# Finer units and new issue lists without filler matmuls, in a two-layer decoder on one core

## The chip, the core and the metric

The kernel runs on one core of a Trainium2 chip. The core has five engines with in-order instruction streams that wait for each other on semaphores: TensorE (PE, matrix products and transposes into PSUM), VectorE (DVE), ScalarE (ACT), GpSimd (POOL) and SyncE (SP, which here issues all DMAs). The metric is the time of one execution on the device in microseconds; lower is better.

## The reference

The input x is 2 x 512 x 128 in float32, with a context of 2 x 77 x 128. Two post-norm decoder layers of three sublayers each work on it:

```python
x = _layernorm(x + _L0_attn_ref(x, ...))      # LN, 8 heads of 8, l2-normed q and k, causal softmax
x = _layernorm(x + _L0_xattn_ref(x, ctx, ctx, projection))   # exp features (32), linear attention
x = _layernorm(x + _L0_ffn_ref(x, ...))       # gate, up, down of 352, operands quantised to FP4 in blocks of 16
x = _layernorm(x + _L1_attn_ref(x, ...))      # one head of 128; its own residual and layer norm inside
x = _layernorm(x + _L1_xattn_ref(x, ctx, ctx, ...))          # 16 heads of 8, rope, band mask of 64
x = _layernorm(x + _L1_ffn_ref(x, ...))       # router, 8 experts of 128x128, top 1
```

`fp4_quant_dequant` takes the largest magnitude of each block of 16, scales the block by it to 6, rounds to the grid 0, 0.5, 1, 1.5, 2, 3, 4, 6 and scales back.

## The kernel before

The two batches (b = 0, 1) are two independent chains of the same units. Rows of x lie on the 128 partitions, in T = 4 tiles of 128 rows for each batch. A unit such as `quant`, `gate` or `self_s2` is a function of b on each engine that takes part in it; all the parts of a unit talk through semaphores. "quant:0" below is unit quant of batch 0.

What each engine does in which order is written out by hand: `MERGES` holds one string for each engine, and `order` reads it. A character 0 or 1 takes the next unit of that batch's list (`PRE + CHAIN`), "a" the next unit of the causal attention of layer 0, "p" the next unit of preparing weights. `run` then issues, for an engine, the functions that it has. So an engine that waits in one unit keeps everything behind it in its string waiting.

```python
def order(merge):
    rest = {"a": [("att", n) for n in range(len(ALL))] + [("flush", 0)], "p": [(u, 0) for u in PREP]}
    rest.update({str(b): [(u, b) for u in PRE + CHAIN] for b in range(B)})
    ahead = {c: iter(units) for c, units in rest.items()}
    return [next(ahead[c]) for c in merge]
...
            for unit, b in ORDERS[engine]:
                if unit in steps:
                    steps[unit](b)
```

The stages of a batch, in the order of `CHAIN`:

- Attention of layer 0: 32 steps n over batch, head group, key tile and pair of heads. `scores(n)` on PE (bf16), exp on ACT, causal mask on POOL (L376), `weigh(n)` on PE (float32 exp by padded V). `att(n)` on PE is scores(n) and then weigh(n - LAG) with LAG = 2.
- `out_T`, `out_n`, `out_p`: transposes, division by the softmax sum, output product, first layer norm.
- `perf_T`, `perf_q`, `perf_o`: linear attention with the context; `perf_o` on DVE divides, adds the residual and takes the norm's statistics.
- `quant`: FP4 of the input of the FFN on DVE, nine operations one after the other (`quantise`, L686 to L705). `quant_T`, `gate`, `up`: transposes and products on PE, silu on ACT.
- `h0` to `h3`: on DVE, for each tile, silu(gate) * up (L832) and the block scales (L686 to L688); POOL scales (L390). `q0` to `q3`: rounding on DVE (L692 to L694), subtraction and scaling back on POOL (L399, L402). h2 and h3 wait until POOL has finished q0 and q1. `hT0` to `hT3` and `d0` to `d3`: transposes and the down product on PE; norm3 on DVE in unit d3.
- `self_T`, `self_qk`, `self_s0` to `self_s4`, `self_h`: attention of layer 1; `self_s` on DVE takes the row maximum of 128x512 scores (nmx, L858). `norm4_end`: the inner layer norm's scaling, with gamma and beta.
- `x_T` to `x_p`: cross attention of layer 1 (the row maxima and differences of DVE in x_s0 and x_s1, L912 and L915).
- `moe_T`, `moe_l`, `moe_c`: router; `y0` to `y3`: for each tile all 8 experts on PE, weighted sums on DVE and ACT, added up on POOL (L415, L417, L420). `norm7` and the output.

Each layer norm takes its reciprocal root on POOL (veps L360, rstd L363, unit `rstd_of`); DVE then computes nbias (L670) and scales two of the four tiles (L681), ACT the other two (L453). All matrix products go through `mm` (L985), transposes through `turn` (L992). `settle` makes DVE wait for its own instruction before the next. `fill` (L987) issues products of the identity whose results nobody reads: 13 in qkv:0, 9 in perf_o:0, 6 in quant_T:0, 13 in up:0, 4 in d3:0, 6 in d3:1, 6 in x_s0:0, 6 in x_s0:1.

Of the kernel before, what the change touches and what calls it, by code (L numbers as in the profile page):

```python
# [103 lines left out]
def build(nc, x, consts, watt, wmid, wexp, ebias, wgu, wdn, rows, out):  # L104
# [3 lines left out]
    with ExitStack() as ctx:  # L108
# [531 lines left out]
        def _(dve):  # L640
# [55 lines left out]
            def quantise(src, dst, p, nblk):  # L696
# [114 lines left out]
            def perf_o(b):  # L811
# [9 lines left out]
                settle(last)  # L821
                norm(b, 2, lambda t: HS[0][b][:, t, :])

            def quant(b):
# [605 lines left out]
```

## Time and profile before

| | |
|---|---|
| median of 2 runs | 219.53 us (218.6 and 220.46) |
| the profiled execution | 221.06 us, span 219.3 us |
| granted TensorE clock, mean | 0.866 of full speed |
| busy in the span: PE / DVE / ACT / POOL | 168.0 / 154.5 / 100.0 / 83.3 us |
| DMA | 3.98 MB, nearly all in the first 15 us and at the end |

The span runs from the first to the last instruction that the profiler saw. A granted clock of 1.0 is 2.4 GHz, 0.5 is 1.2 GHz. Busy time of PE is modelled, and neighbouring products overlap in it.

### The profile page before, as it was taken

What the parts mean: (1) busy time and instruction counts of PE and PEld (TensorE: products, weight loads), DVE (VectorE), ACT (ScalarE), POOL (GpSimd) and SP (SyncE); (2) the same over time, 40 slices, a digit from 0 to 9 for tenths busy, and PEclk for the clock granted to TensorE, in tenths of its full rate; (3) what the DMA queues carried; (4) which work ended last, traced back from release to release, by engine and by line L of the source; (5) the groups of instructions that cost most, each with busy time, mean ns of one, the idle gap of its engine ahead of it and who ended that gap; (6) DMA issues with size and microseconds to landing.
All of it is one profiled execution on the core that took longest, in us unless ns stands there. A gap on an engine that the chain in (4) does not pass through costs nothing.

```text
span 219.3 us, 2854 instructions
## 1 busy us (share of the span) xinstructions
PE 168.0 (77%) x876; PEld 90.0 (41%) x876; DVE 154.5 (70%) x529; ACT 100.0 (46%) x239; POOL 83.3 (38%) x146
## 2 busy tenths in 40 slices
PE   0483899889999967983796599669848799889910
PEld 0441342344443624540574356434425546535400
DVE  2758997889844369697699657687697556567971
ACT  2434789793857341360460325133416308354531
POOL 1502343632435050205567666417022220064882
PEclk9998599999999995699699658955997859999975
DMA  5940000000000000000000000000000000000011
GB/s 170 296 132 1 0 3 1 0 3 0 0 0 6 0 0 0 0 3 0 0 0 0 1 1 0 3 0 0 0 0 3 1 0 0 0 3 0 0 48 48
DMA packets 3025, 3.98 MB, mean 18 GB/s; under 512 B 169, under 2 KB 2602, under 8 KB 2883
## 3 DMA queue, kind: packets, MB, share of 16 engines
q1 hardware_dynamic: 3011, 3.80, 5.8%
q8 instruction: 7, 0.11, 0.2%
q14 instruction: 7, 0.06, 0.1%
HBM read 3.28 MB, written 0.52 MB: 17 GB/s over the span
## 4 chain that ended last, share of the span: by engine, by line
PE 40%; DVE 33%; POOL 11%; ACT 8%; issue 4%; DMA 1%; POOLq 1%; ACTq 0%
PE PS L985 31%; PE PS L992 7%; POOL rstd L363 4%; DVE stats L660 3%; DVE even L693 2%; PE PS L1035 2%; DVE odd L290 2%; DVE hq L694 2%; DVE mv L663 2%; POOL odd L415 2%; DVE ha L686 1%; DMA xbuf<-x_dram 1%; ACT odd L444 1%; POOL hq L399 1%; DVE mxx L912 1%
## 5 line engine op out<-in xcount | busy, mean ns | idle before, releaser
L376 POOL TENSOR_SCALAR_AFFINE_SELECT PR<-PR 128x256 f32<-128x256 f32 x32 | 16.0, 504 | 29.8 <-ACT PR L511 29.6
L360 POOL TENSOR_SCALAR veps<-mv 128x4 f32<-128x4 f32 x14 | 3.2, 228 | 60.2 <-DVE mv L663 60.2
L985 PE MATMUL PS<-PR,odd 128*32 128x512 f32 (+3 forms) x128 | 24.0, 459 | 1.4 <-POOL PR L376 1.1
L511 ACT ACTIVATE PR<-PS 128x1024 f32<-128x1024 f32 (+3 forms) x32 | 21.6, 704 | 4.5 <-PE PS L985 4.5
L444 ACT ACTIVATE even<-PS 128x384 f32<-128x384 f32 (+4 forms) x24 | 11.5, 496 | 15.9 <-PE PS L992 14.6
L985 PE MATMUL PS<-identb 128*128 128x512 bf16 x63 | 18.3, 436 | 0.6 <-POOL rstd L363 0.4
L985 PE MATMUL PS<-we,xtbuf 128*128 128x512 f32 x32 | 16.3, 591 | 0.0
L363 POOL TENSOR_TENSOR rstd<-veps,mhalf 128x4 f32<-128x4 f32 x14 | 14.5, 1038 | 1.2
L992 PE MATMUL PS<-cst,even 128*90 128x128 f32 (+1 forms) x56 | 10.7, 334 | 4.9 <-ACT even L593 3.5
L992 PE MATMUL PS<-cst,xbuf 128*128 128x128 f32 x28 | 7.4, 353 | 8.4 <-DVE xbuf L681 7.2
L444 ACT ACTIVATE odd<-PS 128x64 f32<-128x64 f32 (+4 forms) x20 | 9.3, 506 | 9.4 <-PE PS L1035 4.8
L985 PE MATMUL PS<-wguT,xtbuf 128*128 128x352 f32 x32 | 12.2, 535 | 1.7 <-ACT even L554 1.0
L985 PE MATMUL PS<-xtbuf,odd 128*128 128x512 f32 x16 | 12.7, 913 | 0.9 <-ACT odd L444 0.9
L670 DVE SCALAR_TENSOR_TENSOR nbias<-mv,rstd 128x4 f32<-128x4 f32 x12 | 4.4, 369 | 11.3 <-POOL rstd L363 11.3
L444 ACT ACTIVATE odd<-PS,ow 128x128 f32<-128x128 f32 x32 | 9.1, 369 | 7.2 <-PE PS L985 5.6
L985 PE MATMUL PS<-odd 64*128 64x512 bf16 (+3 forms) x64 | 10.7, 330 | 2.0 <-ACT odd L444 1.2
L453 ACT ACTIVATE xbuf<-PS,nbias,rstd 128x128 f32<-128x128 f32 x12 | 4.6, 454 | 16.0 <-DVE nbias L670 16.0
L444 ACT ACTIVATE xtbuf<-PS 128x512 f32<-128x512 f32 (+1 forms) x8 | 4.3, 538 | 14.9 <-PE PS L992 14.8
L992 PEld LDWEIGHTS PS<-cst,even 128*90 128x90 f32 (+1 forms) x56 | 7.5, 158 | 8.5 <-ACT even L593 4.5
L992 PE MATMUL PS<-cst,odd 128*128 128x128 f32 (+1 forms) x32 | 5.1, 297 | 7.4 <-DVE odd L681 7.4
L390 POOL TENSOR_TENSOR even<-even,hr 128x352 f32<-128x352 f32 x8 | 6.3, 785 | 11.9 <-DVE hr L688 11.9
L399 POOL TENSOR_TENSOR hq<-hq,even 128x352 f32<-128x352 f32 x8 | 7.5, 932 | 8.7 <-DVE hq L694 8.7
(196 smaller groups left out, 396.1 us busy)
## 6 DMA issues: line engine op xcount, KB each, us to landing
wm<-wmid_dram SPq DMA_DIRECT2D x1, 1075.0 KB, 9.4
xbuf<-x_dram SPq DMA_DIRECT2D x2, 256.0 KB, 4.0
we<-wexp_dram SPq DMA_DIRECT2D x1, 512.0 KB, 11.7
out_dram<-hbuf SPq DMA_DIRECT2D x2, 256.0 KB, 2.3
wg<-wgu_dram SPq DMA_DIRECT2D x1, 352.0 KB
ebf<-ebias_dram SPq DMA_DIRECT2D x1, 260.0 KB
cst<-consts_dram SPq DMA_DIRECT2D x1, 217.5 KB, 3.4
wd<-wdn_dram SPq DMA_DIRECT2D x1, 176.0 KB, 10.9
```

What stands on the lines that cost most here:

```text
L290: last = copy(dst, part[i][b][:, t, hs, :].unsqueeze(2).broadcast_to([P, 4, len(at), DH0]))
L363: nc.gpsimd.tensor_tensor(out=rstd[b][:, k, :], in0=veps[b][:, k, :], in1=mhalf[:, :], op=ALU.pow).then_inc(rstd_ready[b], 1)
L376: nc.gpsimd.affine_select(out=p, in_=p, pattern=[[0, 2], [1, P]], compare_op=ALU.is_ge, fill=0.0, base=0, channel_multiplier=-1).then_inc( ...
L390: nc.gpsimd.tensor_tensor(out=blocks(hn[b][:, t % 2, :]), in0=blocks(HF[b][:, t, :]), in1=scale(hr, b, t), op=ALU.mult).then_inc(n_ready[b ...
L399: nc.gpsimd.tensor_tensor(out=hq[b][:, t % 2, :], in0=hq[b][:, t % 2, :], in1=hm[b][:, t % 2, :], op=ALU.subtract).then_inc(fp4_ready[b], 1)
L444: return nc.scalar.activation(dst, src, ACT.Copy, scale=scale)
L453: nc.scalar.activation(dst[b][:, t, :], src(t), ACT.Identity, bias=nbias[b][:, k, t:t + 1], scale=rstd[b][:, k, t:t + 1]).then_inc(ready[t ...
L511: nc.scalar.activation(PR[:, n % SLOTS, :, 0:w], PS[:, 2 * (n % 2):2 * (n % 2) + 2, 0:w], ACT.Exp, scale=8.0).then_inc(exp_done, 1)
L660: last = nc.vector.bn_stats(stats[b][:, k, t, :], src(t))
L670: STT(out=nbias[b][:, k, :], in0=mv[b][:, k, :, 0], scalar=-1.0, in1=rstd[b][:, k, :], op0=ALU.mult, op1=ALU.mult).then_inc(norm_ready[b], 1)
L985: return nc.tensor.matmul(out_, lhsT, rhs, start=start, stop=stop, skip_group_check=True)
L992: return nc.tensor.transpose(out_, in_, ident[0:in_.shape[0], 0:in_.shape[0]])
```

## The change

The 63 products of `fill` are gone, with `fill` itself and LAG. PE's `att` is now scores(n) alone and `weigh` a unit of its own, for which the strings have a character "w"; each string has 242 characters in place of 182, and all four are new. Several units are divided, so that a string can put another batch's work between the parts:

- perf_o on DVE: `perf_a` (division and residual) and `perf_o` (statistics).
- quant on DVE: `quant_a` (block scales), `quant_b` (scaling and rounding) and `quant` (the last two operations), with buffers of its own for each batch.
- h0 to h3 on DVE: `h` (the product) and `s0` to `s3` (the block scales).
- statistics of norm3: in d0 to d3, tile by tile, and not all in d3; those of norm7 in `n0` to `n3`.
- self_h: `self_a` and `self_h`; norm4_end: `norm4_a` (which no longer waits for the reciprocal root), `norm4_b` and `norm4_end`.

```diff
-LAG = 2
@@ order
-    rest = {"a": [("att", n) for n in range(len(ALL))] + [("flush", 0)], "p": [(u, 0) for u in PREP]}
+    rest = {"a": [("att", n) for n in range(len(ALL))] + [("flush", 0)], "p": [(u, 0) for u in PREP],
+            "w": [("weigh", n) for n in range(len(ALL))]}
@@ DVE
+            def mark(at, ins):
+                n_order[0] += 1
+                ins.then_inc(dve_order, 1)
+                at[:] = [n_order[0]]
...
-            def perf_o(b):
+            def perf_a(b):
...
-                settle(last)
+                mark(done[b]["perf"], last)
+
+            def perf_o(b):
+                dve.wait_ge(dve_order, done[b]["perf"][0])
                 norm(b, 2, lambda t: HS[0][b][:, t, :])
...
+            def quant_a(b):
+                wait_x(dve, b, 2)
+                mark(done[b]["quant"], block_scale(X[2][b][:, :, :].rearrange("p t (n k) -> p (t n) k", k=BLK),
+                                                   xa[b][:, :], xs[b][:, :], xr[b][:, :]))
+
+            def quant_b(b):
+                dve.wait_ge(dve_order, done[b]["quant"][0])
+                settle(TT(out=xblk(xn[b]), in0=X[2][b][:, :, :].rearrange("p t (n k) -> p (t n) k", k=BLK), in1=over(xr[b][:, :]), op=ALU.mult))
+                mark(done[b]["quant"], round_fp4(xn[b][:, :], xm[b][:, :], xg[b][:, :]))
+
             def quant(b):
...
+                dve.wait_ge(dve_order, done[b]["quant"][0])
+                settle(TT(out=xg[b][:, :], in0=xg[b][:, :], in1=xm[b][:, :], op=ALU.subtract))
+                TT(out=XQ[b][:, :, :].rearrange("p t (n k) -> p (t n) k", k=BLK), in0=xblk(xg[b]), in1=over(xs[b][:, :]),
+                   op=ALU.mult).then_inc(xq_ready[b], 1)
...
+            def norm4_a(b):
+                dve.wait_ge(var_ready[b], 5)
+                for t in range(T):
+                    last = STT(out=G4[b][:, t, :], in0=HS[1][b][:, t, :], scalar=mv[b][:, 4, t, 0:1], in1=WM("gamma"), op0=ALU.subtract, op1=ALU.mult)
+                mark(done[b]["norm4"], last)
@@ PE
-            def fill(o, n, start=False):
-                for _ in range(n):
-                    mm(o, identb[:, :], identb[:, :].unsqueeze(1).broadcast_to([P, o.shape[-1] // P, P]), start=start)
...
-            def att(n):
-                scores(n)
-                if n >= LAG:
-                    weigh(n - LAG)
```

The new strings, read out for the stretches that matter below. PE, first stretch: qk_T0:0, scores 0 to 2, weigh 0 and 1, scores 3, qk_T1:0, scores 4 and 5, weigh 2, xn_T:1, weigh 3, scores 6 and 7, qkv:1, weigh 4 (before: scores 0 to 2, weigh 0, qk_T1:0, scores 3, weigh 1, scores 4, weigh 2, xn_T:1, scores 5, weigh 3, scores 6, weigh 4, qkv:1). PE, FFN: quant_T:0 gate:0 up:0 quant_T:1 gate:1 up:1 hT0:0 (before: quant_T:0 gate:0 up:0 hT0:0 quant_T:1 gate:1 up:1).

```
DVE before: quant:0 perf_o:1 norm2_end:1 quant:1 h0:0 h1:0 q0:0 h2:0 q1:0 h3:0 q2:0 q3:0 h0:1 h1:1 q0:1 d3:0 h2:1 norm3_end:0 q1:1
DVE after:  quant_a:0 quant_b:0 perf_a:1 perf_o:1 quant:0 norm2_end:1 quant_a:1 quant_b:1 h0:0 quant:1 s0:0 h1:0 s1:0 q0:0 h2:0 s2:0
            q1:0 h0:1 h3:0 s0:1 s3:0 q2:0 d0:0 q3:0 h1:1 s1:1 q0:1 d1:0 h2:1 d2:0 d3:0 s2:1 norm3_end:0 q1:1
DVE before: norm3_end:1 norm4_end:0 self_qk:1 norm5_end:0 self_s0:1 self_s1:1 self_s2:1 x_q:0 self_s3:1 self_s4:1 self_h:1 x_s0:0 x_s1:0 norm4_end:1 norm5_end:1
DVE after:  norm3_end:1 norm4_a:0 norm4_b:0 self_qk:1 norm4_end:0 self_s0:1 self_s1:1 self_s2:1 self_s3:1 norm5_end:0 self_s4:1 self_a:1 self_h:1
            x_q:0 norm4_a:1 norm4_b:1 norm4_end:1 x_s0:0 norm5_end:1 x_s1:0
PE before:  x_o1:1 x_oB:1 y0:0 x_oT:1 x_p:1 y1:0 y2:0 moe_T:1 moe_l:1 y0:1 y3:0 y1:1 y2:1 y3:1
PE after:   x_o1:1 moe_T:0 x_oB:1 moe_l:0 x_oT:1 x_p:1 y0:0 y1:0 moe_T:1 y2:0 moe_l:1 y0:1 y3:0 y1:1 y2:1 y3:1
POOL before: y1:1 norm7:0 y2:1 y3:1 norm7:1        POOL after: y1:1 y2:1 y3:1 norm7:0 norm7:1
```

## Rows read from the trace of the kernel before

**Rows 1.** The page's head, busy us of engines, and its chain that ended last.

```profile
span 219.3 us, 2854 instructions
...
PE 168.0 (77%) x876; PEld 90.0 (41%) x876; DVE 154.5 (70%) x529; ACT 100.0 (46%) x239; POOL 83.3 (38%) x146
...
PE 40%; DVE 33%; POOL 11%; ACT 8%; issue 4%; DMA 1%; POOLq 1%; ACTq 0%
```

**Rows 2.** Stretches: start:end, length, busy us of each engine, granted clock, DMA.

```profile
82.00:124.50 42.50, 30.91 (x123) 18.93 (x124) 35.00 (x92) 14.38 (x22) 16.51 (x21) 0.82 0.00 1
124.50:188.00 63.50, 52.59 (x285) 31.50 (x284) 42.38 (x147) 24.54 (x57) 20.94 (x25) 0.77 0.00 1
```

**Rows 3.** Costliest groups of the page: the products of the identity.

```profile
L985 PE MATMUL PS<-identb 128*128 128x512 bf16 x63 | 18.3, 436 | 0.6 <-POOL rstd L363 0.4
```

**Rows 4.** Timeline of PE, FFN: start us, length, line, tiles, idle before.

```profile
88.35 2.77 PE L985 MATMUL PS<-identb 128*128 128x512 bf16 x6
90.91 3.11 PE L985 MATMUL PS<-wguT,xtbuf 128*128 128x352 f32 x8
...
97.48 2.32 PE L985 MATMUL PS<-identb 128*128 128x512 bf16 x10
...
104.58 0.55 PE L992 MATMUL PS<-cst,PR 128*128 128x128 f32 x3 [3.76 <-POOL PR L402]
...
106.26 6.41 PE L985 MATMUL PS<-wguT,xtbuf 128*128 128x352 f32 x16 [0.69 <-ACT xtbuf L444]
```

**Rows 5.** Timeline of PE, start: transposes xn_T:0, qk_T0:0, qk_T1:0, xn_T:1.

```profile
7.43 1.09 PE L992 MATMUL PS<-cst,odd 128*128 128x128 f32 x4 [7.43 <-DVE odd L681]
...
18.72 1.07 PE L1035 MATMUL PS<-identb,odd 128*128 128x128 bf16 x16 [2.92 <-DVE odd L290]
...
25.05 1.89 PE L1035 MATMUL PS<-identb,odd 128*128 128x128 bf16 x16
...
29.26 0.66 PE L992 MATMUL PS<-cst,odd 128*128 128x128 f32 x4
```

**Rows 6.** Timeline of DVE, FFN: quant:0, perf_o:1, norm2_end:1, scales of h2:0, norm3_end:0.

```profile
82.27 0.69 DVE L686 TENSOR_REDUCE qa<-xbuf 128x32 f32<-128x512 f32 x1 [0.43 <-ACT xbuf L453]
...
86.70 0.69 DVE L705 TENSOR_TENSOR even<-qt,qs 128x512 f32<-128x512 f32 x1
...
89.97 0.38 DVE L663 BATCH_NORM_AGGREGATE mv<-stats 128x2 f32<-128x6 f32 x4
91.82 0.16 DVE L670 SCALAR_TENSOR_TENSOR nbias<-mv,rstd 128x4 f32<-128x4 f32 x1 [1.47 <-POOL rstd L363]
...
104.56 0.52 DVE L686 TENSOR_REDUCE ha<-even 128x22 f32<-128x352 f32 x1 [1.47 <-POOL PR L402]
...
121.94 0.74 DVE L670 SCALAR_TENSOR_TENSOR nbias<-mv,rstd 128x4 f32<-128x4 f32 x1 [0.26 <-POOL rstd L363]
```

**Rows 7.** Timeline of PE: self_s0:0, x_o of batch 1, the last two expert products.

```profile
127.83 2.07 PE L985 MATMUL PS<-xtbuf,odd 128*128 128x512 f32 x2 [0.47 <-ACT odd L444]
...
185.41 1.35 PE L985 MATMUL PS<-even,Vblk 90*32 90x128 f32 x32
...
207.00 1.02 PE L985 MATMUL PS<-we,xtbuf 128*128 128x512 f32 x2
...
208.08 1.02 PE L985 MATMUL PS<-we,xtbuf 128*128 128x512 f32 x2
```

**Rows 8.** Timeline of DVE: norm5_end:0, and the end of self_h:1.

```profile
148.35 1.22 DVE L670 SCALAR_TENSOR_TENSOR nbias<-mv,rstd 128x4 f32<-128x4 f32 x1 [0.66 <-POOL rstd L363]
...
160.69 0.38 DVE L663 BATCH_NORM_AGGREGATE mv<-stats 128x2 f32<-128x6 f32 x4
```

**Rows 9.** Timeline of POOL, tail: the reciprocal root of norm7:0.

```profile
208.30 0.23 POOL L360 TENSOR_SCALAR veps<-mv 128x4 f32<-128x4 f32 x1
208.61 1.04 POOL L363 TENSOR_TENSOR rstd<-veps,mhalf 128x4 f32<-128x4 f32 x1
```

More of the change, by code:

```diff
@@ L204, in build @@
         qn, qm, qt = sb("qn", [P, 512]), sb("qm", [P, 512]), sb("qt", [P, 512])
+        xsmall = each("xsmall", [P, 3, 32])
+        xa, xs, xr = ([m[:, i, :] for m in xsmall] for i in range(3))
+        xn = [m.rearrange("p a r -> p (a r)")[:, 0:S] for m in even["hn"]]
+        xm = [m.rearrange("p a r -> p (a r)")[:, 0:S] for m in even["hm"]]
+        xg = [m.rearrange("p t r -> p (t r)")[:, 0:S] for m in even["SG"]]
         ha, hs, hr = sb("ha", [P, NBH]), each("hs", [P, 2, NBH]), each("hr", [P, 2, NBH])
@@ L654, in newton, with norm, aggregate @@
                 return STT(out=out, in0=t[1], scalar=1.5, in1=y, op0=ALU.add, op1=ALU.mult)
-            def norm(b, k, src, wait=None):
+            def mark(at, ins):
+                n_order[0] += 1
+                ins.then_inc(dve_order, 1)
+                at[:] = [n_order[0]]
+            done = {b: {u: [0] for u in ("quant", "self", "norm4", "perf")} for b in range(B)}
+            def norm(b, k, src):
                 for t in range(T):
-                    if wait:
-                        wait(t)
                     last = nc.vector.bn_stats(stats[b][:, k, t, :], src(t))
                 settle(last)
+                aggregate(b, k)
+            def aggregate(b, k):
                 for t in range(T):
@@ L844, in q, with stats3, unit, stats7 @@
                 return unit
-            def norm3(b):
-                norm(b, 3, sub2(b), lambda t: dve.wait_ge(down_ps[b], t + 1))
+            def stats3(t):
+                def unit(b):
+                    dve.wait_ge(down_ps[b], t + 1)
+                    last = nc.vector.bn_stats(stats[b][:, 3, t, :], sub2(b)(t))
+                    if t == T - 1:
+                        settle(last)
+                        aggregate(b, 3)
+                return unit
+            def stats7(t):
+                def unit(b):
+                    dve.wait_ge(yb_ready[b], t + 1)
+                    last = nc.vector.bn_stats(stats[b][:, 7, t, :], HS[3][b][:, t, :])
+                    if t == T - 1:
+                        settle(last)
+                        aggregate(b, 7)
+                return unit
             def self_qk(b):
@@ L1061, in weigh @@
                 last.then_inc(pv_done, 1)
-            def att(n):
-                scores(n)
-                if n >= LAG:
-                    weigh(n - LAG)
-            def flush(_):
-                for n in range(len(ALL) - LAG, len(ALL)):
-                    weigh(n)
             def prep_a(_):
@@ L1185, in up @@
                     ffn_mm(b, t, 1).then_inc(up_ps[b], 1)
-                if b == 0:
-                    for n in range(2):
-                        fill(bank(1, 2), 5)
-                        pe.wait_ge(h_done[b], n + 1)
-                    fill(bank(1, 2), 3)
             def hT(t):
@@ L1342, in expert @@
                 return unit
-            run("pe", {"xn_T": xn_T, "qkv": qkv, "qk_T0": qk_T(0), "qk_T1": qk_T(1), "att": att, "flush": flush, "prep_a": prep_a, "prep_b": prep_b,
+            run("pe", {"xn_T": xn_T, "qkv": qkv, "qk_T0": qk_T(0), "qk_T1": qk_T(1), "att": scores, "weigh": weigh, "prep_a": prep_a, "prep_b": prep_b,
                  "prep_c0": lambda _: prep_c(0), "prep_c1": lambda _: prep_c(1), "prep_d": prep_d, "out_T": out_T,
```

76 lines of the change are left out of this document (31 added, 45 removed), and 6 rows, old and new, of the table CHAIN.

## The prediction

> **What bounds the kernel now.** I read the head of the page first: in a span of 219.3 us TensorE (PE) is busy for 168.0 and VectorE (DVE) for 154.5, so neither is full, and the chain that ended last is 40% PE, 33% DVE, 11% POOL [rows 1]. That is a chain of latencies through two batches which share the engines. Then the view by stretches: from 82 to 188 us, where both batches go through the FFN, the self attention and the cross attention, DVE is idle for 7.5 of 42.5 and 21.1 of 63.5 us, and the granted clock averages 0.82 and 0.77 [rows 2]. With two levels, 1.0 and 0.5, that makes 15.3 + 29.2 = 44.5 us at 1.2 GHz. Last, PE's and DVE's timelines: which wait ends last at each stage. After 188 us PE runs one expert product behind the other, every 1.08 us, to 209.1 us [rows 7], and 10.2 us of POOL, DVE and output DMA follow.
>
> **The unread matmuls.** There are 63 of them, 18.3 us of busy PE [rows 3]. Where do they lie? The 13 of up:0 run from 97.48 to 100.8, and then PE waits for POOL until 104.58 all the same [rows 4]; six of the other seven places are of this kind. One is not: the six of quant_T:0 last to 91.1 us and hold gate:0 until 90.91, although its transposes ended at 88.6 and their copy some 0.6 us later [rows 4]. That is about 1.7 us, but DVE, after a quant:1 as long as quant:0 (82.27 to 87.4 [rows 6]), comes to h0:0 only at 98.0, so nothing is late by it today. Direct worth of taking them out: 0. If quant:1 no longer covered it, up to 1.7 us would come back; the new list does put h0:0 ahead of the last part of quant:1, and that is counted below.
>
> What they do to the clock is another matter. Four transposes take 1.09 us at 7.43 and 0.66 at 29.26; sixteen take 1.07 us at 18.72, behind 13 unread matmuls, and 1.89 at 25.05 [rows 5]. So the clock was low at the start (whatever the granted clock says there), high behind the unread matmuls, low again at 25. Without them the transposes of qk_T0:0 cost 1.89 - 1.07 = 0.8 us more, on the path. Later falls (six low stretches from 82 to 188 us) come with unread matmuls in place, most of them after waits of PE of 2 to 4 us, and I expect them at about the same stages.
>
> **Attention part (to 77 us): 0.9 us later.** The split of att and weigh lets PE's list place a product anywhere. Batch 1's start hangs on parts0:1 on DVE, which hangs on qkv:1 on PE, and that comes 0.6 us later: +0.8 from the low clock, w1 now stands ahead of qk_T1:0, ScalarE has att:1 and norm0_end:1 ahead of its parts1:0, but w4 now follows qkv:1. One small product (0.3 us) is left for the stretch after 46 us, in which PE hardly waits. Sum 0.9. Bounds: 0, if PE's waits of 0.7, 0.7 and 0.3 us at 40 to 45 us take it all up; 2.7, if the ScalarE queue (late by 2.9 us for parts1:0) is passed on whole.
>
> **FFN (82 to 122 us): 1.5 us earlier.** DVE waits five times here, 5.4 us in all, among them 1.47 us for POOL's reciprocal root (ends at 91.82) and 1.47 for POOL's quantiser (ends at 104.56, and again 4.6 us later) [rows 6]. The divided lists put the last two operations of quant:0 (2 x 0.69) into the first and h0:1 with s0:1 (about 1.5) into the last of these. The second stays: only h2:0 stands between q0:0 and s2:0. A new wait comes: quant:0 now ends behind perf_a:1 and perf_o:1, 3 us later, so quant_T:0, gate:0 (at the low clock) and the first product of up:0 are late, and h0:0, which stands ahead of quant:1 on DVE, waits some 1.3 us; queued behind it are quant:1 and so all of batch 1's FFN. 5.4 becomes 3.9. Batch 1's gate and up, now at 106.26 to 112.7 behind hT0:0 [rows 4], come about 6 us sooner, which lets h0:1 fill that wait and no more. With the 0.9 us from above the third norm of batch 0 (nbias, 121.94 [rows 6]) comes at 121.3.
>
> **Self and cross attention (122 to 187 us).** Here the lists differ most. Today DVE does norm5_end:0 at 148.35 [rows 8], ahead of batch 1's score maxima, and PE puts x_T:0 and x_q:0 between batch 1's scores. The new lists let batch 1 finish its four scores first. Batch 0's norm5_end then waits for the fourth maximum: at the low clock (a score product takes 1.7 to 2.1 us there [rows 7]) it comes at 155.7, and batch 0's cross attention is about 4 us later; batch 1's self_h, which ends at 161.07 [rows 8], ends at 159.7, and its norm4 and norm5 no longer stand behind both x_s of batch 0, so it enters its cross attention 3.4 us sooner (norm5_end:1 at 167 in place of 170.5). Since batch 1 is the one that comes last, I follow it: x_s0:1, x_s1:1 and the transposes end so that x_o1:1 is done at 182.9 where it is 186.76 now [rows 7]: -3.8 us, the clock as today. The other end is that the clock rises some 3 us sooner in both self attentions, because fewer waits lie between their products than today (0.47 us ahead of the product at 127.83 [rows 7]): then x_o1:1 ends at 178.1, -8.6 us.
>
> **Experts and tail.** From x_o1:1 to PE's last product the new order has 4.4 us of moe_T:0, x_oB:1, moe_l:0, x_oT:1 and x_p:1 with their copies, 8 experts of 2.15 us, and 2 us for moe_T:1 and moe_l:1: 23.6, against 22.3 now. PE ends at 206.5 or 201.7, against 209.1. In the tail POOL's norm7:0 (0.23 + 1.04 us and their gaps, 1.33 [rows 9]) now stands behind y3:1. That frees the last two sums, 1.2 us, but norm7:1 waits for norm7:0 on POOL, 0.55 us; net 0.65 earlier. Both outputs then leave within 1.3 us of each other on SP's queue; one takes 2.3 us now, and I count nothing, or up to 1 us if they share bandwidth.
>
> Other edits (marks in place of waits, norm statistics taken tile by tile, norm4_a ahead of the reciprocal root, buffers of its own for quant): under 0.3 us each, or behind another wait (norm3_end:1 stands ahead of norm4_a:0 in the list and waits for the same POOL queue). 0.
>
> **The sum.** Between 2.6 + 0.65 = 3.3 and 7.4 + 0.65 = 8.0 us less; I take 5.2, a little nearer to the end with today's clock, since that is what rows show. The profiled execution took 221.06 us with its span of 219.3; it lies 1.5 above the median of the two runs, 219.53. 219.3 - 5.2 = 214.1 of span, 215.8 for such an execution, 214.3 on the scale of the median. The forecast case is 211.5 to 216.5.
>
> **The rivals.** A: batch 0's delay eats the gain. If its x_p:0 and expert sums, 4 us late, become what y0:0 waits for, PE's experts start at 188 to 189 as now, and only tail and start are left: -0.65 + 0.9, or 219.5; with half of it, 217. For it: DVE still has x_oB:1, moe_l:0 and moe_c:0 in one row with POOL's root between. Against: today y0:0 is held by its place behind x_oB:1, not by batch 0. Chance 0.26, 216.5 to 221.
>
> B, the slower one: the clock does not come back in the sparse stretches. In 82 to 188 us PE is busy for 30.9 + 52.6 us [rows 2]; about 12 are unread matmuls, 34 of the rest already run low, so some 37 us of work run at the full clock today, with 50 unread matmuls ahead of or among them. All of it at half adds 37 us to PE; PE holds 40% of the chain [rows 1], so 15 us, 229; with two thirds of it 224. It decides from 13 us of such work (13 x 0.4 = 5.2, the forecast's gain), and it is slower than now by over 2% from about 24. Places: gate:0 and up:0, the hT and d units, x_s:0. Against it: the longest full stretches, scores and experts, are dense by themselves. The Trainium skill ("TensorE: Matmul & The Clock Gate", Part 1) holds the throttled state to be the default, which activity releases; by that rule taking 63 matmuls out gives B's time and not mine. The rows of the first 27 us agree with it in kind [rows 5]. Chance 0.10.
>
> C: the clock holds, as the lists assume, and does so without help. 44.5 us at half with PE busy in 38 of them would lose 19, times 0.4 is 7.6: 206.7. Nothing in the trace speaks for it. Chance 0.04.
>
> **How the numbers follow.** Forecast 0.60. A change within 2% (215.1 to 223.9 us) is about what a measurement of this kernel can't tell from none. Faster by more: about three quarters of the forecast case, and C: 0.49. Same: the rest of the forecast and A, 0.42. Slower: most of B, 0.09. The range leaves out C and part of the forecast's good end below, and B with the worst of A above: 209 to 221.
>
> **What would show it.** Right: sixteen transposes of qk_T0:0 at about 1.9 us; a wait of DVE ahead of h0:0; quant_T:1 and gate:1 done before hT0:0; norm5_end:0 behind the fourth nmx of batch 1; x_o1:1 before 184; two outputs close together at the end. Wrong: over 60 us at the low clock between 82 and 188 (B), y0:0 with a wait on batch 0's router ahead of it (A), an attention part that ends 3 us late, or DVE waits of 3 us and more at a unit that a new list puts too early, which I looked for only at the places named.

## The result

The changed kernel is slower: 229.53 us (median of 11 runs, 227.39 to 230.31) against 220.2 us (10 runs), a ratio of 1.0418 with a 95% interval of 1.0368 to 1.0467. The prediction, 214.3 us in a range of 209 to 221, missed by sign and by range; what came is the slower side that rival B named. The profiled execution after took 228.15 us. Of new_hot_pool, one of the kernels below, the two slower of the four executions (218.61 and 218.66 us, granted clock 0.906 and 0.913) are not in its ratio; the median of all four is 215.6 us.

The page's head of the changed kernel: the span, busy us of the engines, and the chain that ended last.

```profile
span 226.4 us, 2727 instructions
...
PE 157.8 (70%) x813; PEld 90.2 (40%) x813; DVE 156.4 (69%) x529; ACT 100.7 (44%) x239; POOL 88.1 (39%) x146
...
PE 46%; DVE 33%; POOL 8%; ACT 7%; issue 4%; DMA 1%; POOLq 0%; ACTq 0%
```

Beside [rows 1]: 18.3 us of unread matmuls are gone, yet PE is busy for only 10.2 us less, and its share of the chain has risen from 40 to 46%. What is left on PE has become slower, by about 8 us (an estimate from these two rows, as busy times are modelled). The two stretches of [rows 2] show why (start:end, length, busy us of PE, PEld, DVE, ACT and POOL, granted clock, DMA):

```profile
82.00:124.50 42.50, 25.67 (x96) 18.50 (x95) 33.82 (x88) 12.79 (x18) 17.47 (x21) 0.70 0.00 0
124.50:188.00 63.50, 46.43 (x216) 29.83 (x217) 42.80 (x142) 22.73 (x53) 20.85 (x25) 0.66 0.00 1
```

By the arithmetic of the prediction, (1 - granted clock) x 2 x length, that is 25.5 + 43.2 = 68.7 us at 1.2 GHz, where the kernel before had 44.5. Next PE's timeline (start us, length, line, operation, tiles, count, idle before): qk_T0:0, qk_T0:1, perf_o:0, quant_T:0, gate and up of batch 0, quant_T:1, gate and up of batch 1, hT0:0, d0:0, x_o of batch 1, x_p:1 and the first experts, the last one.

```profile
18.46 1.89 PE L1088 MATMUL PS<-identb,odd 128*128 128x128 bf16 x16 [6.41 <-DVE odd L299]
...
41.35 1.29 PE L1088 MATMUL PS<-identb,odd 128*128 128x128 bf16 x16 [1.88 <-DVE odd L299]
...
74.62 1.15 PE L1045 MATMUL PS<-KVZ,even 32*128 32x129 f32 x8
...
89.24 1.12 PE L1048 MATMUL PS<-cst,even 128*128 128x128 f32 x4 [4.28 <-DVE even L860]
91.73 7.42 PE L1045 MATMUL PS<-wguT,xtbuf 128*128 128x352 f32 x16 [1.37 <-ACT xtbuf L453]
99.32 0.66 PE L1048 MATMUL PS<-cst,even 128*128 128x128 f32 x4 [0.17 <-DVE even L860]
100.66 5.00 PE L1045 MATMUL PS<-wguT,xtbuf 128*128 128x352 f32 x16 [0.69 <-ACT xtbuf L453]
105.50 0.49 PE L1048 MATMUL PS<-cst,PR 128*128 128x128 f32 x3
...
110.59 1.49 PE L1045 MATMUL PS<-wdT,even 128*128 128x128 f32 x6
...
188.43 1.94 PE L1045 MATMUL PS<-even,Vblk 90*32 90x128 f32 x32
...
194.96 0.71 PE L1045 MATMUL PS<-wm,even 128*128 128x128 f32 x4 [0.47 <-ACT even L453]
195.51 0.50 PE L1045 MATMUL PS<-ebp,onesb 65*128 65x512 bf16 x1
195.80 1.91 PE L1045 MATMUL PS<-we,xtbuf 128*128 128x512 f32 x2
197.94 1.58 PE L1045 MATMUL PS<-we,xtbuf 128*128 128x512 f32 x2
...
215.79 1.02 PE L1045 MATMUL PS<-we,xtbuf 128*128 128x512 f32 x2
```

The same 16 products of gate and up take 7.42 us for batch 0, behind a wait of 4.28 us in which PE had nothing, and 5.00 us for batch 1 right after. The six products of d0:0 take 1.49 us, those of the kernel before 0.83 (at 113.34). The first experts take 1.91 and 1.58 us, the last 1.02. The order, on the other hand, is as the strings say: quant_T:1 and gate:1 are done before hT0:0.

DVE in the changed kernel, the rows that answer to [rows 6, 8]: h0:0, norm3:0, norm4_a:0, norm5_end:0 and norm5_end:1.

```profile
97.41 0.52 DVE L866 TENSOR_TENSOR even<-even,PS 128x352 f32<-128x352 f32 x1 [2.52 <-PE PS L1045]
...
123.60 0.74 DVE L687 SCALAR_TENSOR_TENSOR nbias<-mv,rstd 128x4 f32<-128x4 f32 x1 [0.52 <-POOL rstd L372]
...
146.57 3.15 DVE L937 SCALAR_TENSOR_TENSOR odd<-hbuf,mv,wm 128x128 f32<-128x128 f32 x4
...
157.81 0.15 DVE L687 SCALAR_TENSOR_TENSOR nbias<-mv,rstd 128x4 f32<-128x4 f32 x1
...
169.55 0.15 DVE L687 SCALAR_TENSOR_TENSOR nbias<-mv,rstd 128x4 f32<-128x4 f32 x1
```

Norm3:0 comes 1.7 us later than before, norm5_end:1 0.3 us sooner (169.84 before), the last x_o ends 3.6 us later (190.37 against 186.76 [rows 7]), and PE's last product 7.7 us later (216.81 against 209.1). So the 1.7 us by which norm3:0 is late are made up by norm5_end:1, and the loss arises behind it: 3.9 us in batch 1's cross attention, 4.1 from there to PE's end.

### The profile page after: what moved, and what is told of

It reads as the page before. It is cut to its first block, busy times and chain, and to the rows that moved or that the text cites. A ratio compares the mean times of both kernels' runs of the same rounds, so it can differ in the third digit from the quotient of the medians.

```text
span 226.4 us, 2727 instructions
## 1 busy us (share of the span) xinstructions
PE 157.8 (70%) x813; PEld 90.2 (40%) x813; DVE 156.4 (69%) x529; ACT 100.7 (44%) x239; POOL 88.1 (39%) x146
## 4 chain that ended last, share of the span: by engine, by line
PE 46%; DVE 33%; POOL 8%; ACT 7%; issue 4%; DMA 1%; POOLq 0%; ACTq 0%
PE PS L1045 35%; PE PS L1048 9%; POOL rstd L372 3%; DVE hbuf L1029 3%; PE PS L1088 2%; DVE stats L674 2%; ACT odd L453 1%; DVE even L710 1%; DVE odd L299 1%; DVE mv L680 1%; DMA xbuf<-x_dram 1%; DVE mxx L975 1%; POOL hq L408 1%; DVE hq L711 1%; DVE ha L703 1%
## 5 line engine op out<-in xcount | busy, mean ns | idle before, releaser
L385 POOL TENSOR_SCALAR_AFFINE_SELECT PR<-PR 128x256 f32<-128x256 f32 x32 | 17.8, 564 | 22.1 <-ACT PR L520 21.9
L453 ACT ACTIVATE even<-PS 128x384 f32<-128x384 f32 (+4 forms) x24 | 11.7, 495 | 26.0 <-PE PS L1048 24.2
L1045 PE MATMUL PS<-PR,odd 128*32 128x512 f32 (+3 forms) x128 | 21.2, 493 | 0.6 <-POOL PR L385 0.6
L1048 PE MATMUL PS<-cst,even 128*90 128x128 f32 (+1 forms) x56 | 12.0, 364 | 8.7 <-DVE even L860 4.4
L1045 PE MATMUL PS<-we,xtbuf 128*128 128x512 f32 x32 | 17.8, 639 | 0.0
L1045 PE MATMUL PS<-xtbuf,odd 128*128 128x512 f32 x16 | 11.3, 829 | 0.9 <-ACT odd L453 0.9
L1045 PE MATMUL PS<-odd 64*128 64x512 bf16 (+3 forms) x64 | 9.5, 340 | 3.1 <-ACT PR L520 1.8
L1088 PE MATMUL PS<-identb,odd 128*128 128x128 bf16 x64 | 5.7, 259 | 8.3 <-DVE odd L299 8.3
L1048 PE MATMUL PS<-cst,PR 128*128 128x128 f32 x24 | 5.2, 338 | 8.8 <-POOL PR L411 8.8
L1048 PEld LDWEIGHTS PS<-cst,xbuf 128*128 128x128 f32 x28 | 4.4, 174 | 16.9 <-DVE xbuf L698 12.4
L299 POOL COPY odd<-odd 128x96 bf16<-128x96 bf16 x16 | 7.0, 476 | 9.4 <-DVE odd L750 9.4
```

Of the source, the lines that this page charges most:

```text
L299: last = copy(dst, part[i][b][:, t, hs, :].unsqueeze(2).broadcast_to([P, 4, len(at), DH0]))
L385: nc.gpsimd.affine_select(out=p, in_=p, pattern=[[0, 2], [1, P]], compare_op=ALU.is_ge, fill=0.0, base=0, channel_multiplier=-1).then_inc( ...
L453: return nc.scalar.activation(dst, src, ACT.Copy, scale=scale)
L1045: return nc.tensor.matmul(out_, lhsT, rhs, start=start, stop=stop, skip_group_check=True)
L1048: return nc.tensor.transpose(out_, in_, ident[0:in_.shape[0], 0:in_.shape[0]])
L1088: last = nc.tensor.transpose(qk_bank(b, c)[:, pair, t * P:(t + 1) * P], src, identb[:, :])
```

## The experiments

The theory: without the 63 unread matmuls the clock stays low for longer, and that is the whole loss. The rival: the new lists or the divided units are bad by themselves. The experiments give ratios to the kernel before, on the same chip. The table collects them with the trace's marks: us at 1.2 GHz between 82 and 188 us as above, the nbias on DVE of norm2_end:0 (where the FFN begins), norm3:0 and norm5_end:1, and the first expert product on PE (which the new list has behind x_p:1, the old one ahead of x_oT:1, so that this last mark compares only kernels with the same list). Each row of marks is one execution.

| kernel | ratio, 95% interval | low clock | norm2_end:0 | norm3:0 | norm5_end:1 | experts |
|---|---|---|---|---|---|---|
| before | 1 | 44.5 | 81.16 | 121.94 | 169.84 | 188.18 |
| after | 1.0418 (1.0368 to 1.0467) | 68.7 | 80.34 | 123.60 | 169.55 | 195.80 |
| old_nofill | 1.0198 (1.0077 to 1.0319) | 54.7 | 83.74 | 124.53 | 171.97 | 192.27 |
| new_oldfill | 0.9991 (0.994 to 1.0043) | 44.5 | 80.46 | 122.35 | 166.54 | 187.67 |
| new_hot | 0.9735 (0.9653 to 0.9816) | 3.4 | 80.12 | 119.83 | 160.85 | 181.55 |
| new_pool | 1.0467 (1.0365 to 1.057) | 67.8 | 81.62 | 125.77 | 171.85 | 198.14 |
| old_hot | 1.0104 (1.0012 to 1.0196) | 29.7 | 80.47 | 121.07 | 166.75 | 189.16 |
| old_hot2 | 0.986 (0.9807 to 0.9913) | 20.8 | 83.86 | 124.47 | 169.25 | 188.31 |
| hot_ffn | 1.0328 (1.0252 to 1.0404) | 44.0 | 80.15 | 119.86 | 165.13 | 190.80 |
| hot_selfx | 1.0204 (1.014 to 1.0268) | 42.9 | 81.06 | 124.65 | 169.18 | 189.87 |
| hot_nostart | 0.9844 (0.973 to 0.9957) | 7.2 | 79.78 | 119.48 | 160.49 | 181.18 |
| new_hot_pool | 0.9593 (0.9493 to 0.9692) | 3.4 | 80.28 | 121.40 | 161.16 | 181.86 |
| new_hotter | 0.9691 (0.9647 to 0.9735) | 3.4 | 79.23 | 118.96 | 159.03 | 179.72 |
| new_b0_hot | 1.0148 (1.0067 to 1.0229) | 24.2 | 80.38 | 124.36 | 171.18 | 196.28 |
| new_b0_hot2 | 1.014 (1.0088 to 1.0193) | 24.1 | 80.38 | 120.08 | 168.88 | 193.67 |

The traces of old_hot2 (220.88 us), new_b0_hot (228.58) and new_b0_hot2 (226.07) are of executions 1 to 2% above the median of their kernel (218.69, 223.93 and 222.05), those of hot_ffn (221.51) and hot_nostart (213.6) of executions nearly 2% below it (225.0 and 217.39).

### Lists or clock: old_nofill, new_oldfill, new_hot

old_nofill removes from the kernel before every `fill` and the waits that belong to it. new_oldfill and new_hot give `fill` back to the changed kernel, new_oldfill with 50 unread matmuls in the old places (the 13 of up:0 have none in the new list), new_hot with 122. An example of each:

```diff
--- old_nofill
                 last.then_inc(xT_ps[b], 1)
-                if b == 0:
-                    fill(bank(0, 3), 6)
--- new_hot, in hT(t)
                     last.then_inc(hqT_ps[b], 1)
+                    if (b, t) == (0, 0):
+                        pe.wait_ge(h_done[0], 2)
+                        fill(bank(0, 1), 14)
```

> The kernel before without its 63 unread products and the waits that go with them; units and lists as before. Clock theory (the loss of the change is TensorE's clock): low stretches between 82 and 188 us grow from 44.5 to 60 us or more, ratio to the kernel before 1.015 to 1.03. List theory (the loss is in the order of the new lists): the unread products lie in PE's waits, so ratio 0.995 to 1.005.

> The changed kernel with unread products only where the kernel before had them (13 behind qkv:0, 9 behind perf_o:0, 6 behind quant_T:0, 4 behind hT0:1 for d3:0, 6 behind d3:1, 6 behind each x_s; none behind up:0, where the new list goes straight on). Clock theory: part of the clock comes back, ratio 0.99 to 1.02, and the products behind quant_T:0 hold gate:0 up by 1 us or more because DVE has nothing left to cover it. List theory: 1.03 or more, as the change itself.

> The changed kernel with unread products of the identity put into nearly every wait of PE that its own trace shows over 1 us (13 behind qkv:0, 10 and 14 behind perf_o, 3 behind quant_T:0, 14 behind hT0:0 and d0:0, 10 behind hT0:1, 7 behind d1:1, 10 behind d3:1, 5 behind self_s3:1, 8 behind x_q:0, 9 behind x_s0:0, 5 behind x_p:0). Clock theory: under 25 us at the low clock from 82 us to the last expert, and the time that was forecast for the change, ratio 0.965 to 0.985. List theory: the clock comes back but the order still holds batch 0 up, ratio 1.02 or more.

The ratios of all three lie where the theory put them; the low clock of old_nofill, 54.7 us, stayed under the 60 that it named. Taking the 63 unread matmuls out costs the old lists 2.0% (4.35 us of 219.58; 0.8 to 3.2%), taking the 50 out of the new ones, from new_oldfill to after, 4.3% (9.4 us). The new lists are worth 0.1% with unread matmuls in the old places, so they are not bad by themselves, and not good either. With 122 unread matmuls in nearly every wait of PE over 1 us the same lists are 2.65% faster than the kernel before. So taking them out costs the new lists about twice what it costs the old ones.

The count of us at the low clock gives no price for this. In the fixed stretch it grows by 10.2 us for the 4.35 and by 24.2 for the 9.4, 0.43 and 0.39 us of time each; from 75 us to the end of the span it is 16 and 30 us (by windows of 1 us), or 0.27 and 0.31; from after to new_hot 65.3 us less bring 15.0 us, 0.23. The marks show what decides: the stage. In old_nofill 2.6 us of the loss are there at norm2_end:0, ahead of the stretch. From norm2_end:0 to norm3:0 the old lists take 40.8 us at a granted clock of 0.82 (before), 40.8 at 0.70 (old_nofill) and 40.6 at 0.92 (old_hot): there, in these traces, the clock costs them nothing. The new lists take 39.7 at 0.96 (new_hot), 41.9 at 0.73 (new_oldfill) and 43.3 at 0.70. The largest part of what the changed kernel loses against new_oldfill, 5.1 us, lies between norm5_end:1 and the first expert.

The stretches of old_nofill, new_oldfill and new_hot, in this order:

```profile
82.00:124.50 42.50, 28.16 (x98) 17.61 (x98) 33.50 (x94) 15.54 (x24) 17.34 (x25) 0.70 0.00 0
124.50:188.00 63.50, 45.78 (x232) 29.86 (x232) 45.08 (x152) 24.22 (x56) 21.69 (x26) 0.77 0.00 1
```

```profile
82.00:124.50 42.50, 27.70 (x109) 19.31 (x109) 35.05 (x92) 13.44 (x20) 17.43 (x21) 0.73 0.00 1
124.50:188.00 63.50, 50.92 (x289) 31.26 (x290) 45.51 (x158) 24.68 (x58) 21.13 (x25) 0.83 0.00 1
```

```profile
82.00:124.50 42.50, 33.93 (x159) 19.61 (x158) 35.89 (x93) 14.55 (x22) 19.14 (x23) 0.96 0.00 1
124.50:188.00 63.50, 52.73 (x329) 30.25 (x330) 50.45 (x172) 25.95 (x64) 22.41 (x28) 1.00 0.00 1
```

In new_hot gate and up of batch 0 take 5.00 us in place of 7.42, and DVE comes to h0:0 without a wait (in the changed kernel it waits 2.52 us there). PE and DVE of new_hot:

```profile
91.50 5.00 PE L1045 MATMUL PS<-wguT,xtbuf 128*128 128x352 f32 x16 [1.18 <-ACT xtbuf L453]
```

```profile
93.97 0.69 DVE L711 SCALAR_TENSOR_TENSOR even<-even 128x512 f32<-128x512 f32 x1
94.76 0.52 DVE L866 TENSOR_TENSOR even<-even,PS 128x352 f32<-128x352 f32 x1
```

### A wait of DVE for POOL: new_pool

norm4_a:0 takes 3.15 us beside two additions of POOL in self_T:1. new_pool moves these behind norm4_end:0 in POOL's list.

```diff
+move("pool", ("self_T", 1), ("norm4_end", 0))
```

> The changed kernel with one unit moved in POOL's list: self_T:1 (two additions of 128x512) behind norm4_end:0 and not ahead of it. In the changed kernel's trace norm4_a:0 on DVE takes 3.15 us beside these additions where it needs 1.13. If that is part of the loss: norm4_a:0 at 1.1 to 1.3 us and 1.5 to 2 us less in all, ratio to the kernel before 1.033 (the change itself: 1.042). If the 2 us are swallowed by the wait for self_qk:1 that follows on DVE: 1.040 to 1.044.

Nothing was won (1.0467, interval 1.0365 to 1.057): at the low clock the 2 us are no part of the loss. norm4_a:0 takes 1.13 us in this trace, and behind norm4_b:0 the copy in self_qk:1 now waits 1.75 us for PE, where the changed kernel has no wait. What the 2 us are at the high clock comes below.

### The old lists at a higher clock: old_hot, old_hot2

```diff
--- old_hot, in up(b)
-                    fill(bank(1, 2), 3)
+                    fill(bank(1, 2), 15)
--- old_hot2 on top of it, in x_o(half)
+                        if b == 0:
+                            fill(PS[:, BASE[b] + 2, :], 7)
```

> The kernel before, its old lists and its places of unread matmuls, with more of them where PE still waits: 15 in place of 3 at the end of up:0, 14 for 4 in d3:0, 10 for 6 in d3:1, 14 for 6 in x_s0:0; fewer where they hold up work: 3 for 6 in quant_T:0 and in x_s0:1. If the low clock is what costs, whatever the lists: taking the 63 out of the old lists added 17 us of low clock (44.4 to 61.4 us from 75 us to the end) for 4.4 us of time, 0.26 us per us, and the dense ones of new_hot took 75 us of low clock from the new lists for 15.6 us, 0.21 per us. With the low clock down from 44 to about 5 us that is 8 to 10 us: ratio 0.955 to 0.963, better than new_hot's 0.9735, and the divided lists are then worth nothing, or less, at the full clock. If the divided lists are what gains once the clock is high: the stretches fall to the full clock here too, but the ratio stays at 0.985 to 1.00.

> old_hot with more unread matmuls where its clock still fell, in batch 1's cross attention (low for 17 us from 168.5 to 189.5): 7 behind x_o1:0, 4 behind x_oT:0, 9 for 3 in x_s0:1. It tells what the old lists are worth at a clock as high as new_hot's. From norm5_end:1 to the first expert the kernel before takes 18.1 us (169.84 to 187.96), old_hot 22.1 (166.75 to 188.8). If the divided lists are worth something of their own at the full clock: 4 us less than old_hot, a ratio of 0.99, still 1.5% or more above new_hot's 0.9735. If the clock is everything and the lists nothing: 0.978 or less.

old_hot took neither expectation: its low clock came down to 29.7 us only, and what was left lay for the most part from 168.5 to 189.5 us, in batch 1's cross attention; there it lost more than the 3.1 us that it had won by norm5_end:1. So 14.8 us less of low clock than in the kernel before brought it no time. old_hot2 covers that place and comes to 0.986, 0.4% better than its first expectation and above new_hot by 1.3%. As 20.8 us of low clock are left in its trace, this doesn't tell what the lists alone are worth at an equal clock.

### Where the low clock costs: hot_ffn, hot_selfx, hot_nostart

```diff
--- hot_ffn, against new_hot (and so on: none at the start, none from d1:1 on)
-                    if (b, t) == (1, 3):
-                        fill(bank(0, 3), 5)
--- hot_selfx, against new_hot (and so on: none ahead of d1:1)
-                fill(bank(0, 2), (10, 14)[b])
```

> The changed kernel with unread matmuls in the FFN alone (65: 10 and 14 in perf_o, 3 in quant_T:0, 14 in hT0:0, 10 in hT0:1, 14 in d0:0), none at the start, in self or cross attention. If the clock acts where it is high and no further: of the 15.6 us between the changed kernel and new_hot, 3.8 come before norm3:0 (123.60 to 119.83), the rest behind it; so 4 us less than the changed kernel's 1.042, a ratio of 1.022 to 1.028, with low stretches from 125 us on as in the changed kernel (about 50 us). If a clock once raised stays up through the denser self attention: 10 us less, 0.99 to 1.00, with under 25 us low from 125 us on.

> The changed kernel with unread matmuls only from d1:1 on (44: 7 in d1:1, 10 in d3:1, 5 in self_s3:1, 8 in x_q:0, 9 in x_s0:0, 5 in x_p:0). If the loss is local: 10 to 11 us less than the changed kernel, 0.99 to 0.995, with the FFN as slow as in the changed kernel (norm3:0 at 123.6). If the early ones are needed to bring the clock up for what follows: the first 20 us of the self attention stay low, and the ratio is 1.005 to 1.02.

> new_hot without the 13 unread matmuls of qkv:0. If they still do at the start what they did in the kernel before (sixteen transposes in 1.07 us in place of 1.89): 0.8 us later, ratio 0.977. If they do not any more, as in the profiled execution of new_hot, in which those transposes took 1.89 us: 0.9735 as new_hot, or a little less, since they stand in PE's queue ahead of qk_T0:0.

The stretches of hot_ffn, then of hot_selfx:

```profile
82.00:124.50 42.50, 33.88 (x159) 19.82 (x159) 35.88 (x93) 14.56 (x22) 19.13 (x23) 0.96 0.00 1
124.50:188.00 63.50, 46.74 (x251) 31.11 (x251) 43.20 (x140) 22.69 (x52) 19.52 (x23) 0.68 0.00 1
```

```profile
82.00:124.50 42.50, 26.56 (x97) 18.57 (x95) 33.54 (x86) 12.81 (x18) 16.58 (x20) 0.69 0.00 0
124.50:188.00 63.50, 53.35 (x311) 31.35 (x311) 45.21 (x150) 25.35 (x58) 21.98 (x27) 0.87 0.00 1
```

In hot_ffn the clock is local: norm3:0 is as early as in new_hot, and from 133.5 us on, in a wait of PE of 3.22 us, the clock falls and is low for most of the stretch:

```profile
134.59 0.87 PE L1052 MATMUL PS<-cst,PR 128*128 128x128 f32 x3 [3.22 <-POOL PR L411]
```

By its ratio it wins 0.9% against the changed kernel, less than the 1.4 to 2.0% expected. But its executions lie between 221.51 and 225.72 us, and the traced one, the lowest, is 2.7% better than the changed kernel (221.51 of 218.32 is 1.0146), so the size of this part stays open. hot_selfx wins 2.1%, not the 4.7 to 5.2% of "local": low stretches from 125 to 135.5 and from 148.5 to 156 us remained, in the self attention, where new_hot keeps the full clock; that is the second expectation, at the upper end of its ratios. hot_ffn, with the early unread matmuls, has the full clock from 125 to 133 us, so these help the clock of the next stage, if not for long. Both together, hot_nostart, win 5.7% by the ratios, where the sum is 3.0%; with the spread of hot_ffn and of hot_nostart itself (213.6 to 218.9 us) that surplus is not shown. The traced executions compare like this: with 44.5 us of low clock new_oldfill took 219.74 us (1.0007 of the kernel before on its chip), with 44.0 hot_ffn took 1.0146, and there nearly all of it lies in self and cross attention; the count of us alone is no measure.

The 13 matmuls at the start stay undecided: 0.9844 and 0.9735 have intervals that overlap.

### The best version: new_hot_pool, new_hotter

new_hot_pool is new_hot with the move of new_pool; new_hotter has some 20 unread matmuls more, for instance:

```diff
-                        fill(bank(0, 1), 14)
+                        fill(bank(0, 1), 16)
```

> new_hot with self_T:1 on POOL moved behind norm4_end:0, so that its two additions no longer run beside norm4_a:0 on DVE, whose four operations took 3.14 us there and 1.13 elsewhere. If those 2 us are on the path once the clock is high: ratio 0.964. If something else comes as late, as in the kernel without unread matmuls, where the same move gave nothing: 0.972 to 0.978.

> new_hot_pool with some 20 more unread matmuls in the waits of PE that are left (17 for 14 in perf_o:1, 5 for 3 in quant_T:0, 16 for 14 in hT0:0 and d0:0, 12 for 10 in hT0:1, 11 for 7 in d1:1, 13 for 10 in d3:1, 12 for 9 in x_s0:0). Executions of new_hot_pool lay at 210 to 213 us with a granted clock of 0.951 and at 218.6 with 0.906 to 0.913. If the spread is the clock's, falling in some executions at the waits that are left: the executions come together at 210 to 214 us, 0.955 to 0.97, with a clock over 0.94. If more unread matmuls hold up what stands behind them on PE: 0.97 to 0.99 at the same high clock, and PE's waits behind them gone.

At the high clock the move shortens its stage. norm4_a:0 in new_hot_pool is short again:

```profile
141.91 1.13 DVE L945 SCALAR_TENSOR_TENSOR odd<-hbuf,mv,wm 128x128 f32<-128x128 f32 x4
```

and from norm3:0 to the first expert it takes 60.5 us, new_hot 61.7: 1.3 of the 2 us arrive. That the whole time falls by as much is not shown: the two intervals overlap (0.9593 and 0.9735), and the traced spans are 210.9 and 210.5 us. The spread of new_hot_pool was the clock's, as far as new_hotter tells: its six executions lie between 210.39 and 212.25 us with granted clocks of 0.944 to 0.958, and its ratio is 0.9691 (0.9647 to 0.9735), 3.1% faster than the kernel before.

### The order of the batches: new_b0_hot, new_b0_hot2

Rival A: batch 0's late entry into its cross attention costs. Both kernels put the first units of batch 0's cross attention back between batch 1's scores, new_b0_hot in new_hot_pool, new_b0_hot2 in new_hotter without the 8 unread matmuls of x_q:0. From x_s0:0 on batch 0 keeps the new places, behind norm4_b:1. The moves on DVE and PE:

```diff
+move('dve', ('norm5_end', 0), ('self_s0', 1))
+move('pe', ('x_T', 0), ('self_s1', 1))
+move('pe', ('x_q', 0), ('self_s2', 1))
+move('dve', ('x_q', 0), ('self_s3', 1))
+move('pe', ('x_qT', 0), ('self_s3', 1))
```

with norm5_end:0, x_T:0 and x_qT:0 moved likewise on ACT.

> new_hot_pool with batch 0's norm5_end, x_T, x_q and x_qT moved back between batch 1's scores, as the kernel before has them. If batch 0's late entry into its cross attention costs time (rival A of the prediction): 1 to 2 us less than new_hot_pool. If batch 1 sets the end: norm5_end:1 comes 1 to 2 us later, and the ratio is 0.005 to 0.01 above new_hot_pool's.

> new_hotter with batch 0's norm5_end, x_T, x_q and x_qT moved back between batch 1's scores, as the kernel before has them, and without the 8 unread matmuls of x_q:0, which in new_b0_hot came to stand ahead of batch 1's fourth score. If batch 0's late entry into its cross attention costs time (rival A of the prediction): 1 to 2 us less than new_hotter, ratio 0.96 to 0.965. If batch 1 sets the end, as the forecast had it, with 3.4 to 3.8 us for entering sooner: norm5_end:1 comes 3 to 4 us later than in new_hotter, ratio 0.983 to 0.988. If new_b0_hot's 12 us were the order's and not the 8 matmuls': above 1.00.

Both are at 1.014 to 1.015, so the 8 unread matmuls were not the point. This mixed order costs 4.5% against new_hotter, the third expectation of new_b0_hot2 and more than the forecast's mechanism alone had. PE in new_b0_hot2: x_T:0 and batch 1's third and fourth score; then DVE: batch 1's first maximum, norm5_end:0, and the other three maxima.

```profile
149.15 0.73 PE L1068 MATMUL PS<-cst,xbuf 128*128 128x128 f32 x2 [2.77 <-DVE xbuf L714]
149.67 1.92 PE L1061 MATMUL PS<-xtbuf,odd 128*128 128x512 f32 x2
...
154.11 2.08 PE L1061 MATMUL PS<-xtbuf,odd 128*128 128x512 f32 x2
```

```profile
145.33 0.69 DVE L927 TENSOR_REDUCE nmx<-PS 128x1 f32<-128x512 f32 x1 [0.21 <-PE PS L1061]
146.59 1.22 DVE L703 SCALAR_TENSOR_TENSOR nbias<-mv,rstd 128x4 f32<-128x4 f32 x1 [0.56 <-POOL rstd L388]
147.73 1.62 DVE L714 TENSOR_SCALAR xbuf<-hbuf,mv,rstd 128x128 f32<-128x128 f32 x2
149.27 0.68 DVE L927 TENSOR_REDUCE nmx<-PS 128x1 f32<-128x512 f32 x1
151.63 0.69 DVE L927 TENSOR_REDUCE nmx<-PS 128x1 f32<-128x512 f32 x1 [1.68 <-PE PS L1061]
156.23 0.69 DVE L927 TENSOR_REDUCE nmx<-PS 128x1 f32<-128x512 f32 x1 [3.91 <-PE PS L1061]
```

x_T:0 makes PE wait 2.77 us for norm5_end:0; batch 1's third score stands behind it, and right there the clock falls (a score of 1.92 us; 1.02 at the full clock). The fourth maximum starts at 156.23, in new_hotter at 147.10. The order and the clock can't be told apart in this: the wait costs by itself, and behind it the clock is low, from 149 to 163 us. Batch 0 is not sooner either: its norm5_end:0 comes at 146.59 us, in new_hotter at 147.99, and its x_o1 is done at 178.1, in new_hotter at 164.9. So these two kernels do not test rival A, which needs a batch 0 that comes sooner; what stands against A is PE's timeline at the top, in which y0:0 follows x_p:1 without a wait.

## Why the prediction was wrong

**The step that failed** is in "the unread matmuls": "Later falls (...) come with unread matmuls in place (...) and I expect them at about the same stages". The stages were about right: by windows of 1 us both traces have six low stretches there. What the forecast put at nothing is their length without unread matmuls: 79 to 97 us in place of 81 to 93, 110 to 121 in place of 105 to 110, and later 161 to 179 and 185 to 193 in place of 163 to 168 and 174 to 181. In all, 24.2 us of low clock came on top (68.7 against 44.5), well over the 60 that the prediction named as the sign of B. The kernel now has longer waits of PE: 2.45 us ahead of perf_T:1, where nine unread matmuls stood, and 4.28 us ahead of quant_T:0, which is the new list's (4.79 in new_oldfill); the kernel before has none over 1.2 us from 75 us to quant_T:0. That 63 matmuls of no direct worth could carry the full clock through other stages was priced as a rival only. The Trainium skill ("TensorE: Matmul & The Clock Gate", Part 1) calls the throttled state the default, which activity releases; the traces agree, with 1.2 GHz for 68.7 us between 82 and 188 us without unread matmuls and for 3.4 with 122.

**The size of B.** B gave 229 us and 229.53 were measured, which is luck. Its sum took 37 us more of PE's work at 0.4 us each, 15 us, on top of the forecast with its gain of 5.2. About 8 us more of PE's work came against the kernel before, and 11 against new_oldfill (161.5 us busy, 15.0 of them unread), for losses of 9.3 and 9.4 us: about 1 us each, not 0.4. The gain of 5.2 did not come, and it did not come in new_oldfill either, with 50 unread matmuls and the same 44.5 us of low clock as before the change (0.9991).

**Attention part.** Predicted 0.9 us later; perf_o:0 starts on PE at 74.62, before at 75.54: 0.9 sooner. The delay in the first half was there (qk_T0:0 takes 1.89 us as predicted, qk_T0:1 is at 41.35 against 40.90), but the stretch after 46 us gave back more than the 0.3 us that I had counted, past the lower bound of 0. The new lists hide the slow start: norm2_end:0 is at 80.34 with 1.89 us for qk_T0:0 and at 80.46 with 1.07 (new_oldfill). The old ones pass it on: 81.16 with 1.07, 83.74 with 1.89 (old_nofill) and 83.86 with 1.84 (old_hot2). Which of the moves does this is open.

**FFN.** The new wait ahead of h0:0 came, with 2.52 us for 1.3. All of it is the low clock's: gate:0 starts at 91.73, and at the full clock (new_hot, 91.50) there is no wait at all. Norm3:0 came at 123.60, not at 121.3. The gain of 1.5 us that was forecast for this stage came in no kernel in full: from norm2_end:0 the stage takes 43.3 us, 2.5 more than before; 41.9 in new_oldfill; and at the high clock 39.7 (new_hot) against 40.6 for the old lists (old_hot), 0.9 us sooner.

**Self and cross attention.** The order had the effect predicted: norm5_end:0 behind the fourth maximum (157.81, forecast 155.7) and norm5_end:1 sooner. In new_oldfill, which has today's 44.5 us of low clock, norm5_end:1 is at 166.54 (forecast 167) and x_o1:1 ends at 182.62 (forecast 182.9). In part that is luck: norm3:0 comes 1 us later there than forecast (122.35 for 121.3), and from it to norm5_end:1 it takes 44.2 us in place of 45.7. In new_hot x_o1:1 ends 57.1 us behind norm3:0, and the forecast's other end had 56.8 (178.1 - 121.3). In the changed kernel it took 66.8.

**Experts and tail.** 23.6 us from x_o1:1 to PE's end was a second step that missed, since it was made from rows at the full clock. It took 26.4 us (190.37 to 216.81), and 25.7 in new_oldfill, where this ate the gain: x_o1:1 ends 4.1 us sooner than before, PE 0.8 (208.30 against 209.10). The rows of new_oldfill, x_o of batch 1, the first experts and the last:

```profile
181.27 1.35 PE L1045 MATMUL PS<-even,Vblk 90*32 90x128 f32 x32
...
187.67 1.92 PE L1045 MATMUL PS<-we,xtbuf 128*128 128x512 f32 x2
...
189.80 1.22 PE L1045 MATMUL PS<-we,xtbuf 128*128 128x512 f32 x2
...
207.28 1.02 PE L1045 MATMUL PS<-we,xtbuf 128*128 128x512 f32 x2
```

In new_hot it takes 24.0. The tail, from PE's last product to the end of the span, is 9.6 us where it was 10.2, and 0.65 less was predicted: POOL's two roots for norm7 now run back to back, behind the last sums.

```profile
219.90 0.23 POOL L369 TENSOR_SCALAR veps<-mv 128x4 f32<-128x4 f32 x1
220.21 1.04 POOL L372 TENSOR_TENSOR rstd<-veps,mhalf 128x4 f32<-128x4 f32 x1
221.23 0.23 POOL L369 TENSOR_SCALAR veps<-mv 128x4 f32<-128x4 f32 x1
```

**The other rivals.** A: y0:0 follows x_p:1 on PE without a wait, so its sign did not come (its sum, 219.53 - 0.65 + 0.9, is 219.8, not 219.5). C: the clock does not hold without help, with 68.7 us at 1.2 GHz in the changed kernel.

## What to carry to other kernels

A product that nobody reads and that hides in a wait may not be free to remove: its worth is the clock of the real products behind it, so look, place by place, at what runs next on PE, how long PE would wait without it, and whether the list has slack there (the old FFN had it, the divided one did not). Count the loss by stages, not by us at the low clock. The new lists didn't keep the clock while their waits stayed; with the waits filled, a move on POOL that was worth nothing before shortened its stage by 1.3 us. A sum made from rows at the full clock holds only where the clock is shown to be there after the change.

## What the runs showed of the hardware

Some operations of VectorE took several times as long beside GpSimd: the four of norm4_a:0 (two inputs in SBUF) took 3.15 us while POOL ran its additions, and 1.13 when these were moved away (new_pool, new_hot_pool); in new_b0_hot2 a nbias took 1.22 us in place of 0.15. POOL in the changed kernel at that time:

```profile
146.94 2.63 POOL L417 TENSOR_TENSOR odd<-xbuf,wm 128x512 f32<-128x512 f32 x2 [1.12 <-ACT xbuf L462]
```

The Trainium skill ("SBUF — State Buffer", section "SBUF: two separate sides") describes a pair of ports that the two engines share as an exclusive lock, which DVE needs for an operation with two SBUF inputs while GpSimd runs one that reads SBUF. These rows agree with that: POOL's additions, with inputs in SBUF, end at 149.57, norm4_a:0 at 149.72.

The 13 unread matmuls at the start don't give the same clock in each trace: behind them the sixteen transposes of qk_T0:0 took 1.07 to 1.09 us in the traces of before, old_hot, new_oldfill, new_hot_pool, new_hotter and new_b0_hot2, but 1.26 in new_b0_hot, 1.84 in old_hot2 and 1.89 in new_hot.
